# Vision transformer block on one core: probabilities times values, two row tiles in one run of matmuls

## The diff under test

`times_values` no longer takes a row tile. It multiplies both row tiles of the quad before in one run, behind the third step (j = 2) of a quad, where it multiplied one behind the second and one behind the fourth step. The waits, the operands and the number of matmuls are the same; behind the loop the single call does what the two calls did.

```diff
@@ -908,27 +908,26 @@
                                     part(stack_k[s], KM, h0 + h, b, COLS[T]),
                                     part(stack_q[s], KM, h0 + h, b, slice(0, S)), start=True, stop=True)
                             last.then_inc(sc_full, 1)
-                        if scores is not None and q > 0 and j % 2 == 1:
-                            times_values(scores, q - 1, j // 2)
+                        if scores is not None and q > 0 and j == 2:
+                            times_values(scores, q - 1)
                         between(step)
 
-            def times_values(scores, q, T):
-
+            def times_values(scores, q):
 
                 s, u, number, lent = scores
                 four, b = divmod(q, IMGS)
-                if T == 0:
-                    pe.wait_ge(exp_done, STEPS * number + 4 * (q + 1))
-                    if b == 0 and four != 1 and above(FOURS * number + four // 2):
-                        pe.wait_ge(av_read, FOURS * number + four // 2)
-                    if b == 0 and four == 1 and above(lent):
-                        pe.wait_ge(read[LENT], lent)
-                for h in range(4):
-                    last = nc.tensor.matmul(av_bank[four % 2][2 * DH * h:2 * DH * (h + 1), b * S:(b + 1) * S],
-                                            val[s][:, 2 * b + T, 4 * four + h, :],
-                                            probs[:, q % 2, T, h, :], start=T == 0, stop=T == 1)
-                if T == 1:
-                    last.then_inc(av_full, 1)
+                pe.wait_ge(exp_done, STEPS * number + 4 * (q + 1))
+                if b == 0 and four != 1 and above(FOURS * number + four // 2):
+                    pe.wait_ge(av_read, FOURS * number + four // 2)
+                if b == 0 and four == 1 and above(lent):
+                    pe.wait_ge(read[LENT], lent)
+                for T in range(2):
+                    for h in range(4):
+                        last = nc.tensor.matmul(
+                            av_bank[four % 2][2 * DH * h:2 * DH * (h + 1), b * S:(b + 1) * S],
+                            val[s][:, 2 * b + T, 4 * four + h, :], probs[:, q % 2, T, h, :],
+                            start=T == 0, stop=T == 1)
+                last.then_inc(av_full, 1)
 
             def attention_rows(B, s, four, number):
 
@@ -1027,8 +1026,7 @@
                 core(scores, maxima, beside)
                 if scores is not None:
                     attention_rows(B, s, 1, scores[2])
-                    times_values(scores, QUADS - 1, 0)
-                    times_values(scores, QUADS - 1, 1)
+                    times_values(scores, QUADS - 1)
                 if maxima is not None:
                     max_columns(B, 1 - s, maxima[2])
                 if scores is not None:
```

## What the kernel has to compute

```python
tokens = concat([cls, einsum('npi,di->npd', patches, W_map) + b_map]) + pos
x = layernorm over the whole image (tokens) * ln_w + ln_b
q, k, v = per-head linear maps of x                      # 12 heads of 16
att = softmax(q @ k.T / sqrt(16)); h = tokens + att @ v   # first attention
q, k, v = split(layernorm(h) @ w_attn + b_attn)
w = softmax(q @ k.T / sqrt(16)); h = h + (w @ v) @ w_proj + b_proj   # second attention
h = h + layernorm(ffn(layernorm(h)))
```

## Where the time went without the edit

| | before |
|---|---|
| time, median of 3 runs | 4732.45 us (4731.08 to 4734.24) |
| profiled execution | 4730.39 us, span 4728.6 us |
| mean granted TensorE clock | 0.965 of full speed |
| busy PE / PEld / DVE | 4253.4 (90%) / 2933.7 (62%) / 3405.9 us (72%) |
| busy ACT / POOL | 2305.6 (49%) / 2097.8 us (44%) |
| PE idle before scores (L906), most of it until ACT probs L499 | 67.2 us |
| PE idle before maxima (L884), most of it until DVE maxes L624 | 176.2 us |

### Its profile

How to read it: one execution, slowest core, us unless ns; L and a number is a source line. 1 busy time by engine, 2 the same in 40 slices (tenths; PEclk the granted TensorE clock), 3 DMA queues, 4 the chain that set the end, 5 groups by cost and what they waited for, 6 DMA issues and landing times.

```text
span 4728.6 us, 118311 instructions
## 1 busy us (share of the span) xinstructions
PE 4253.4 (90%) x37256; PEld 2933.7 (62%) x37256; DVE 3405.9 (72%) x9433; ACT 2305.6 (49%) x5441; POOL 2097.8 (44%) x2375
## 2 busy tenths in 40 slices
PE   6899999999999999999999999999999999999986
PEld 4566666666666666666666666666666666666653
DVE  4777777777777777777777777777777777777763
ACT  1444544544554555455445445445445545554452
POOL 3444444444444444444444444444444444444432
PEclk8999999999999999999999999999999999999997
DMA  3344444444444445435444444444444444454431
GB/s 94 76 72 73 73 73 74 70 73 77 70 69 78 73 66 80 74 62 80 72 68 76 71 73 72 73 74 70 72 78 70 68 79 73 64 81 75 62 50 24
DMA packets 389118, 337.45 MB, mean 71 GB/s; under 512 B 56016, under 2 KB 380752, under 8 KB 380752
## 3 DMA queue, kind: packets, MB, share of 16 engines
q1 hardware_dynamic: 389072, 336.85, 43.4%
HBM read 81.23 MB, written 19.37 MB: 21 GB/s over the span
## 4 chain that ended last, share of the span: by engine, by line
PE 68%; DVE 16%; issue 7%; ACT 5%; POOL 3%; DVEq 0%; SPq 0%; ACTq 0%; DMA 0%; POOLq 0%
PE sc_bank L906 11%; PE mx_bank L884 11%; PE work L970 10%; PE av_bank L927 9%; PE work L981 8%; DVE xn L691 6%; PE work L938 5%; PE work L927 4%; PE work L957 4%; DVE maxes L624 3%; PE work L992 2%; PE work L1113 2%; POOL tok L424 2%; DVE bst L680 2%; DVE h_next L769 2%
## 5 line engine op out<-in xcount | busy, mean ns | idle before, releaser
L624 DVE TENSOR_REDUCE maxes<-mx_bank 128x2 f32<-128x394 f32 (+1 forms) x3072 | 1649.4, 560 | 743.5 <-PE mx_bank L884 723.6
L499 ACT ACTIVATE probs<-sc_bank 128x394 f32<-128x394 f32 (+1 forms) x3072 | 1435.4, 498 | 482.7 <-PE sc_bank L906 475.0
L884 PE MATMUL mx_bank<-stack_k,stack_q 96*128 96x197 bf16 (+1 forms) x6144 | 1019.5, 253 | 176.2 <-DVE maxes L624 165.7
L906 PE MATMUL sc_bank<-stack_q,stack_k 99*128 99x197 bf16 (+1 forms) x6144 | 1035.4, 251 | 67.2 <-ACT probs L499 58.6
L375 POOL TENSOR_TENSOR parts<-rest,ones 128x394 bf16<-128x394 f32 x384 | 331.4, 863 | 1317.6 <-DVE rest L667 1317.6
L884 PEld LDWEIGHTS mx_bank<-stack_k,stack_q 96*128 96x128 bf16 (+1 forms) x6144 | 545.6, 107 | 562.3 <-DVE maxes L624 270.3
L906 PEld LDWEIGHTS sc_bank<-stack_q,stack_k 99*128 99x128 bf16 (+1 forms) x6144 | 532.2, 106 | 317.7 <-ACT probs L499 252.6
L1012 PE MATMUL work<-const,xin 128*128 128x192 f32 (+1 forms) x3072 | 546.0, 328 | 0.9 <-DVE down_b L614 0.8
L927 PE MATMUL av_bank<-probs,val 128*32 128x197 f32 x8192 | 528.3, 341 | 0.0
L1012 PEld LDWEIGHTS work<-const,xin 128*128 128x128 f32 (+1 forms) x3072 | 457.5, 166 | 28.6 <-DVE down_b L614 1.3
L389 POOL TENSOR_TENSOR var_eps<-mv,eps 128x4 f32<-128x4 f32 x192 | 53.5, 279 | 890.6 <-DVE mv L685 890.6
(11 more groups left out here) (118 smaller groups left out, 6630.2 us busy)
## 6 DMA issues: line engine op xcount, KB each, us to landing
xin<-x_dram SPq DMA_DIRECT2D x64, 1182.0 KB, 5.2
stack_q<-parts SPq DMA_DIRECT2D x768, 98.5 KB, 3.6
stack_k<-parts SPq DMA_DIRECT2D x768, 98.5 KB, 4.9
stack_q<-parts SPq DMA_DIRECT2D x768, 49.2 KB, 4.4
stack_k<-parts SPq DMA_DIRECT2D x768, 49.2 KB, 2.4
out_dram<-res SPq DMA_DIRECT2D x64, 192.0 KB
out_dram<-res SPq DMA_DIRECT2D x64, 103.5 KB
stack_q<-mparts SPq DMA_DIRECT2D x384, 9.2 KB
```

What stands on the lines that cost most here:

```text
L499: nc.scalar.activation(probs[0:ROWS[T], q % 2, T, 2 * hp:2 * hp + 2, :], sc_bank[step % 2][0:ROWS[T], 0:2 * S].rearrange("p (h s) -> p h s ...
L624: nc.vector.tensor_reduce(maxes[0:ROWS[T], 2 * b + T, h:h + 2], mx_bank[step % 2][0:ROWS[T], 0:2 * S].rearrange("p (h s) -> p h s", h=2), ...
L884: last = nc.tensor.matmul(mx_bank[step % 2][0:ROWS[T], h * S:(h + 1) * S], part(stack_q[s], KS, h0 + h, b, COLS[T]), part(stack_k[s], KS, ...
L906: last = nc.tensor.matmul(sc_bank[step % 2][0:ROWS[T], h * S:(h + 1) * S], part(stack_k[s], KM, h0 + h, b, COLS[T]), part(stack_q[s], KM, ...
```

## On the chip

Change in run time: +4.4%.

The changed kernel takes 4940.47 us (median of 4, 4936.83 to 4944.09) against 4731.76 us before: slower, ratio 1.0441 [1.0428, 1.0454], +208.7 us. The profiled execution's span is 4935.8 us, its mean granted clock 0.924 where it was 0.965.

What follows compares the result with a forecast made beforehand. It took the core's loop through PE and ScalarE's exponentials as the limit: +1.0 us a core, less hidden transposes and head and tail gains, leaves about +0.2; 128 cores make +25 us, so 4757 us, range 4675 to 4815.

Steps and rivals of the forecast that it cites:

- the sign: Whole kernel: slower, predicted 4757 us; chances slower 0.60, same 0.15, faster 0.25.
- The step that failed: Sum over the attention cores: about +0.2 us a core left, 128 cores make +25 us.
- The mechanism in the core: Attention core: all 16 matmuls between third and fourth score step leave ScalarE nothing to read after two filled banks; +1.0 us.
- the loop from run to run: Attention core, one run with the probabilities to the next: 2.63 us against 2.38, 0.25 longer, four times in a core.
- the four transposes: Attention core: PE work of 0.44 us that PE's new waits can hide.
- The strongest way to the other side: Attention cores: exponentials keep up, all 134 us come off, 4598 us; half gives 4665; chance of faster 0.25.

## Review

### Why the forecast had the sign right and a tenth of the size

- The main cause of the measured +208.7 us (4731.76 to 4940.47) is TensorE's clock, not the waits in the attention core: about 165 us of it. Behind three waits of TensorE (PE), 0.63 us each, for the normalised rows (`xn`), between the second core of a turn and the up projection, the granted clock fell to about half (0.53) for some 6.8 us in each turn; before the change it was 1.00 there. With these three waits filled by products that nobody uses, the changed kernel took 4735.74 us instead of 4940.47, with its waits in the core unchanged (153.4 us for the exponentials). The same fill put into the kernel before left it at 4732.88 us. These 205 us are more than the 165 because the fill also kept the other low stretch of a turn away in about every second turn.
- The step that failed: the forecast summed the quads of the cores, carried that to the end (+25 us) and took the rest of the turn for unchanged. So the sum had no term for time lost to the clock, and gave no reason for that; the term measured 2.8 us a turn, about 165 us. The forecast took the clock as given: the table before the change showed a mean of 0.965, and the forecast didn't ask where in the turn the missing 0.035 lay, behind which waits, and whether another stretch of the turn stood close to the same fall.
- The mechanism in the core was right. It was forecast that a joined run of 16 matmuls with the probabilities leaves ScalarE nothing to read in its two score banks, so that the loop from run to run grows from 2.38 to 2.63 us; it measured 2.57. The way there differs in part: the traced chain holds one exponential of 0.50 us and two score products behind it, 0.36 and 0.20, with a maxima product of 0.17 between them, where the forecast had two exponentials, 0.88 together, and one score product of 0.36. PE's wait for ScalarE hides the four transposes, as forecast. The first core of a turn got 0.28 us longer, the second 0.04, so 0.16 a core where 0.2 was forecast.
- The change's own price is larger than its cores, though: with the clock held high in both kernels by fillers ahead of both low stretches of a turn, the change costs 44.1 us (4690.23 against 4646.13), 0.63 us a turn. Half of that is the 0.32 us of the two cores. Another 0.2 us lies right behind the first core: the embedding now waits there for VectorE (16.2 us in 60 waits for `att`, none before), and the time from the last transposes to its first product went from 0.48 to 0.69 us. That term was missing in the forecast, which is therefore also short by its own measure (25 against 44).
- The strongest way to the other side, that the exponentials keep up and the 134 us of saved PE work come off, fell. With the clock held high in both kernels PE's busy time did fall, from 4349.4 to 4285.0 us, by 64 us and not by 134. But its idle time grew by 107 us, and PE's wait for the exponentials is most of that: 58.7 us without the change, 153.8 with it.
- What is left of the 209 us beside the 44 is clock, about 165: 1.35 us a turn lost to the low clock before, 4.15 after, 2.8 more in each of some 60 turns.

The Trainium skill, page "TensorEngine Tiling (Array Packing)", section "Key Properties", says that changing the tiling mode drains the engine. The trace agrees with a price for leaving a run of 128 x 32 tiles: the matmul pair behind a run took 0.28 to 0.29 us in the chain instead of 0.17; that the drain is its cause no run shows. One such price less is about half of what one run of 16 saves against two of 8 (the rest is the run itself, 0.80 us against 2 x 0.47). It was no gain here, since the quads now wait for the exponentials.

Why the same three waits were harmless before is shown only in part. One unused product, put into the kernel before at the end of the first core with no new wait inside the cores, made a turn about 0.6 us longer, brought the low clock to this place in some turns and cost 104.6 us. In that one kernel the three waits are 0.62 to 0.64 us both in turns that keep the clock and in a turn that loses it. So neither the length of these waits nor the attention cores decide alone. That it is where the waits fall in time is the reading that is left, and it is argued: no run moved them by themselves. The changed kernel with a product of 0.33 us left out ahead of the waits stayed at 4939.89 us, but there they came only 0.06 us earlier. From which shift on the clock falls wasn't measured. The Trainium skill, page "TensorE: Matmul & The Clock Gate", section "What's actually happening", says that "the default state is throttled, and activity releases the throttle". The trace agrees as far as it goes: gaps of the engine stood ahead of the falls that were looked at, and filling them kept the clock at 1.00 over a whole turn.

### What to carry to other kernels

Before pricing a change in a loop on TensorE, look at the granted clock by stretches of one turn, not at its mean: a turn that holds a low stretch, or a group of short waits like these three, can change by more than its own work does: here a turn about 0.6 us longer cost 104.6 us in one kernel and 208.7 in another. To find out what a change itself costs, fill the waits in both kernels with harmless products and compare those; fill those ahead of every low stretch, since filling one group alone changed the clock in another place too. And where two banks stand between two engines, a longer run of other work on the engine that fills them can leave the other one nothing to read: here PE's wait for ScalarE grew from 58.6 to 153.3 us.

### What the runs showed of the hardware

- The clock fell behind three gaps of 0.62 to 0.64 us with 0.3 us of work between them, not only behind a long gap, and with the same gaps it stayed up in another kernel (4731.76 against 4940.47 us), and in some turns of a kernel that lost it in others.
- Filling the waits in one place changed the clock in another: three unused f32 products ahead of the up projection also kept it up in the embedding, in about every second turn (turns of 70.93 and 72.26 us).
- Unused work can make a kernel faster: six unused f32 products a turn, in the waits ahead of the low stretches, made the kernel before faster, 4646.13 us against 4732.79, ratio 0.9782 [0.9743, 0.9821]. One such product in another place cost 104.6 us.
